# A two-layer graph network with a mixture of experts: edges counted per half group, work moved between VectorE and ScalarE, a weight load moved

### What is the reference?

```python
dst = jnp.minimum((1250 * jax.random.uniform(key, (40000,)) ** 2.0).astype(jnp.int32), 9999)
_o = jnp.argsort(dst, stable=True)
src = src[_o]
dst = dst[_o]
...
x_norm = layer_norm(x, norm_g, norm_b)
out1 = gat_conv(x_norm, src, dst, W1, a_src1, a_dst1, b1, H1, C1, N)
out2 = gat_conv(out1, src, dst, W2, a_src2, a_dst2, b2, H2, C2, N)
combined = jnp.concatenate([x, out2], axis=-1)
return combined @ Wu + bu
```

### What does the change do?

- The smallest and largest target are found per half group (columns 0 and 1, columns 2 and 3 of each group), and each half has its own base. The span goes from 40 to 20 targets, so a one-hot key has 200 columns instead of 400; a group's products are two blocks of 200 columns, added one after the other, each with its base in a register.
- The fourth of a group's source tiles is made by VectorE with a comparison; ScalarE makes three.
- The rows of x are normalised by ScalarE (Identity with scale and bias); VectorE only finds the scale and the shift, and the shift is kept for graph_attention, which no longer computes it.
- W2 is loaded during the counting, into a tile held for both stages.
- The general loop goes by windows of 20 targets. The diff has no line of the host's part.

```diff
@@ -27,7 +27,9 @@
 CHUNK = 4
 GROUPS = 80
 LISTED = GROUPS + 1
-WIN = 40
+HALVES = 2
+SPAN = CHUNK // HALVES
+WIN = 20
 KEYS = T * WIN
 PAD_SRC = 4095
 NEG = -3.0e38
...
@@ -119,11 +121,13 @@
         inside = sb("inside", [P, LIST])
         shift = sb("shift", [P, LIST])
         column_ids = sb("column_ids", [P, KEYS], F16)
-        group_hi = sb("group_hi", [P, LISTED])
-        lo = sb("lo", [LISTED, 1])
-        hi = sb("hi", [LISTED, 1])
-        bases = sb("bases", [LISTED, LISTED + 1])
-        base_i = sb("base_i", [1, LISTED + 1], I32)
+        half_hi = sb("half_hi", [P, HALVES, LISTED])
+        lo = sb("lo", [LISTED, HALVES])
+        hi = sb("hi", [LISTED, HALVES])
+        too_wide = sb("too_wide", [LISTED, HALVES])
+        BASES = HALVES * LISTED
+        bases = sb("bases", [LISTED, BASES + 1])
+        base_i = sb("base_i", [1, BASES + 1], I32)
         RING = 4
         hot_src = [sb(f"hot_src{b}", [P, CHUNK, P], BF16) for b in range(RING)]
...
 
         dot = sb("dot", [P, H1, C1])
         flat = dot[:, :, :].rearrange("p k c -> p (k c)")
+        part_i = sb("part_i", [P, 2, LIST], I32)
         src_i, dst_i = flat[:, 0:LIST].bitcast(I32), flat[:, LIST:2 * LIST].bitcast(I32)
-        group_lo = flat[:, 2 * LIST:2 * LIST + LISTED]
-        part_i = sb("part_i", [P, 2, LIST], I32)
+        half_lo = part_i[:, :, :].rearrange("p w n -> p (w n)")[:, 0:BASES].bitcast(F32).rearrange(
+            "p (s g) -> p s g", s=HALVES)
         zeros = keep["h2"][:, :, :].rearrange("p t c -> p (t c)")[:, 0:D]
 
         ps_t = ctx.enter_context(nc.psum_tensor("ps_t", [P, 2, 512], F32))
...
@@ -226,6 +233,7 @@
                     load_x(t)
                 sp.wait_ge(pairs_ready, PER_TILE)
                 sp.dma_start(wu[:, :, :], a["Wu"][0:D, :].rearrange("(k p) n -> p k n", p=P)).then_inc(wu_in, 16)
+                sp.dma_start(w2[:, :, :], a["W2"].rearrange("(k p) n -> p k n", p=P)).then_inc(keep["w2_in"], 16)
...
@@ -273,6 +281,13 @@
                     nc.scalar.activation(std[:, 1:2], mean_var[:, t, 1:2], ACT.Sqrt, bias=eps_twice[:, 0:1],
                                          scale=1.0 + EPS).then_inc(std_ready, 1)
 
+                def normalise(t):
+                    act.wait_ge(scale_ready, t + 1)
+                    if t >= 2:
+                        act.wait_ge(turned, t - 1)
+                    nc.scalar.activation(x0[t % 2][:, :], acc[:, t, :], ACT.Identity, bias=x_shift[:, t:t + 1],
+                                         scale=rstd[:, t, 0:1]).then_inc(x0_ready, 1)
+
...
@@ -280,12 +295,12 @@
 
                 def sources(hot_s, g, signal, count):
 
-                    for c in range(CHUNK):
+                    for c in range(CHUNK - 1):
                         last = nc.scalar.activation(hot_s[:, c, :], column_ids[:, 0:P], ACT.Abs,
                                                     bias=src_r[:, ds(g * CHUNK + c, 1)], scale=-1.0)
                     last.then_inc(act_step, 1)
                     act.wait_ge(act_step, count)
-                    every = hot_s[:, :, :].rearrange("p c n -> p (c n)")
+                    every = hot_s[:, 0:CHUNK - 1, :].rearrange("p c n -> p (c n)")
                     nc.scalar.activation(every, every, ACT.Relu, bias=ones[:, 0:1], scale=-1.0).then_inc(signal, 1)
...
                 for g in range(2):
                     sources(hot_src[g], g, sources_ready, g + 1)
                 roots(0)
+                normalise(0)
...
@@ -305,11 +321,13 @@
                             if g >= 2:
                                 act.wait_ge(pairs_ready, g - 1)
                             sources(hot_src[(g + 2) % RING], g + 2, sources_ready, g + 3)
+                        if slot == 3 and t + 1 < T:
+                            normalise(t + 1)
                         if slot == 7 and t + 1 < T:
                             take_turned(x0_t[(t + 1) % 2], t + 2)
...
-                wide = act.value_load(base_i[0:1, LISTED:LISTED + 1], min_val=0, max_val=LISTED)
+                wide = act.value_load(base_i[0:1, BASES:BASES + 1], min_val=0, max_val=BASES)
                 with act.If(wide > 0):
                     with act.Fori(0, NP // WIN) as w:
...
                 pe.wait_ge(range_found, 1)
-                nc.tensor.transpose(ps_c[0:LISTED, 0, 0:P], group_lo, ident[:, :])
-                nc.tensor.transpose(ps_c[0:LISTED, 0, P:2 * P], group_hi[:, :], ident[:, :]).then_inc(range_turned, 1)
-                pe.wait_ge(base_found, 2)
-                nc.tensor.matmul(ps_c[:, 1, 0:LISTED + 1], ones[0:LISTED, :], bases[:, :], start=True,
+                for n, ends in enumerate((half_lo, half_hi[:, :, :])):
+                    for half in range(HALVES):
+                        col = (HALVES * n + half) * P
+                        last = nc.tensor.transpose(ps_c[0:LISTED, 0, col:col + P], ends[:, half, :], ident[:, :])
+                last.then_inc(range_turned, 1)
+                pe.wait_ge(base_found, HALVES + 1)
+                nc.tensor.matmul(ps_c[:, 1, 0:BASES + 1], ones[0:LISTED, :], bases[:, :], start=True,
                                  stop=True).then_inc(base_spread, 1)
 
-                def pair_products(b, out):
+                def pair_products(b, out, halves):
+
                     for c in range(CHUNK):
-                        last = nc.tensor.matmul(out[:, 0:KEYS], hot_src[b][:, c, :], hot_key[b][:, c, :],
-                                                start=(c == 0), stop=(c == CHUNK - 1))
+                        half = c * halves // CHUNK
+                        last = nc.tensor.matmul(out[:, half * KEYS:(half + 1) * KEYS], hot_src[b][:, c, :],
+                                                hot_key[b][:, c, :], start=(c == 0), stop=(c == CHUNK - 1),
+                                                skip_group_check=True)
                     return last
 
...
                         if g >= RING:
-                            pe.wait_ge(pairs_added, g - RING + 1)
-                        pair_products(g % RING, ps_c[:, g % RING, :]).then_inc(pairs_ready, 1)
+                            pe.wait_ge(pairs_added, HALVES * (g - RING + 1))
+                        pair_products(g % RING, ps_c[:, g % RING, :], HALVES).then_inc(pairs_ready, 1)
...
                 with pe.If(wide > 0):
                     with pe.Fori(0, NP // WIN) as w:
                         with pe.Fori(0, GROUPS) as g:
                             pe.wait_ge(gen_keys, w * GROUPS + g + 1)
                             pe.wait_ge(gen_src, w * GROUPS + g + 1)
-                            pair_products(0, ps_c[:, 0, :]).then_inc(gen_pairs, 1)
+                            pair_products(0, ps_c[:, 0, :], 1).then_inc(gen_pairs, 1)
...
@@ -402,30 +426,35 @@
                 nc.vector.tensor_scalar(part_i[:, 0, :], src_i, P - 1, None, ALU.bitwise_and).then_inc(dve_step, 1)
                 nc.vector.tensor_scalar(part_i[:, 1, :], src_i, 7, None, ALU.logical_shift_right).then_inc(dve_step, 1)
                 dve.wait_ge(dve_step, step.up(3))
-                grouped = dst_f[:, :].rearrange("p (g c) -> p g c", c=CHUNK)
-                nc.vector.tensor_reduce(group_lo, grouped, AX_X, ALU.min)
-                nc.vector.tensor_copy(src_r[:, :], part_i[:, 0, :])
-                nc.vector.tensor_reduce(group_hi[:, :], grouped, AX_X, ALU.max).then_inc(range_found, 1)
+                in_halves = dst_f[:, :].rearrange("p (g s c) -> p s g c", s=HALVES, c=SPAN)
+                nc.vector.tensor_copy(src_r[:, :], part_i[:, 0, :]).then_inc(dve_step, 1)
                 nc.vector.tensor_scalar(src_j[:, :], part_i[:, 1, :], float(WIN), None, ALU.mult).then_inc(dve_step, 1)
-                dve.wait_ge(dve_step, step.up())
+                nc.vector.tensor_reduce(half_hi[:, :, :], in_halves, AX_X, ALU.max)
+                dve.wait_ge(dve_step, step.up(2))
+                nc.vector.tensor_reduce(half_lo, in_halves, AX_X, ALU.min).then_inc(range_found, 1)
                 nc.vector.tensor_tensor(keys[:, :], src_j[:, :], dst_f[:, :], ALU.add).then_inc(dve_step, 1)
                 dve.wait_ge(range_turned, 1)
-                nc.vector.tensor_reduce(lo[:, :], ps_c[0:LISTED, 0, 0:P], AX_X, ALU.min).then_inc(dve_step, 1)
-                nc.vector.tensor_reduce(hi[:, :], ps_c[0:LISTED, 0, P:2 * P], AX_X, ALU.max).then_inc(dve_step, 1)
+                turned_ends = ps_c[0:LISTED, 0, :].rearrange("g (e s p) -> g e s p", e=2, s=HALVES)
+                nc.vector.tensor_reduce(lo[:, :], turned_ends[:, 0, :, :], AX_X, ALU.min).then_inc(dve_step, 1)
+                nc.vector.tensor_reduce(hi[:, :], turned_ends[:, 1, :, :], AX_X, ALU.max).then_inc(dve_step, 1)
                 dve.wait_ge(dve_step, step.up(3))
                 nc.vector.tensor_scalar(lo[:, :], lo[:, :], float(NP - WIN), None, ALU.min).then_inc(dve_step, 1)
                 dve.wait_ge(dve_step, step.up())
                 nc.vector.tensor_tensor(hi[:, :], hi[:, :], lo[:, :], ALU.subtract).then_inc(dve_step, 1)
```

(89 more changed lines are left out.)

### What did one profiled run look like?

The page is one execution under the profiler, slowest core; times in us unless marked ns, Lnnn a source line. Parts: engine busy times, 40 slices in busy tenths (PEclk is TensorE's granted clock), DMA queues, the critical chain, the costliest instruction groups (busy, mean ns, idle before and its releaser), DMA issues. The chain is left out here.

```text
span 1511.3 us, 24068 instructions
## 1 busy us (share of the span) xinstructions
PE 1265.2 (84%) x7020; PEld 1118.7 (74%) x7021; DVE 901.6 (60%) x1706; ACT 509.4 (34%) x1008; POOL 591.1 (39%) x483
## 2 busy tenths in 40 slices
PE   5877777879998597879999993887899999999960
PEld 3433335569998386669999993887899999999960
DVE  5888888968885795547775551333343444444445
ACT  5777871157772285321211110111111111111110
POOL 4000000000000000660017756889887763547885
PEclk9999999989999889979999996999999999999985
DMA  5577200201100100882349957666766653545558
GB/s 197 202 293 293 111 2 21 70 1 36 36 0 1 69 3 16 263 291 95 124 159 397 341 190 245 211 218 214 226 221 211 205 187 117 181 157 173 175 196 280
DMA packets 100775, 242.87 MB, mean 161 GB/s; under 512 B 11681, under 2 KB 45355, under 8 KB 99948
## 3 DMA queue, kind: packets, MB, share of 16 engines
q1 hardware_dynamic: 67532, 137.53, 27.3%
q10 hardware_dynamic: 26784, 73.15, 13.8%
q0 software_dynamic: 6400, 31.46, 6.0%
HBM read 156.32 MB, written 85.78 MB: 160 GB/s over the span
## 5 line engine op out<-in xcount | busy, mean ns | idle before, releaser
L1447 POOL TENSOR_TENSOR w_lo<-raw,w_hi 128x768 fp32r<-128x768 f32 x162 | 301.1, 1859 | 176.4 <-PE banks L1605 94.8
L1605 PE MATMUL banks<-w_hi,x_hi 128*128 (+1 forms) x828 | 294.7, 356 | 51.6 <-POOL w_lo L1447 51.6
L1744 ACT CAST x_hi<-banks 128x384 fp32r<-128x384 f32 x140 | 67.3, 481 | 644.1 <-issue 193.0
L1605 PE MATMUL banks<-w_hi,x_lo 128*128 (+1 forms) x828 | 283.1, 342 | 0.0
L1605 PE MATMUL banks<-w_lo,x_hi 128*128 (+1 forms) x828 | 282.5, 341 | 0.0
L851 PE MATMUL banks_a<-h,weights 128*128 128x194 f32 (+1 forms) x1200 | 185.2, 316 | 27.1 <-DVE weights L995 26.5
L851 PEld LDWEIGHTS banks_a<-h,weights 128*128 128x128 f32 x1200 | 182.7, 195 | 33.3 <-DVE weights L995 28.6
L1605 PEld LDWEIGHTS banks<-w_hi,x_hi 128*128 128x128 f32 x828 | 160.4, 194 | 53.2 <-issue 53.2
L1605 PEld LDWEIGHTS banks<-w_lo,x_hi 128*128 128x128 f32 x828 | 160.2, 193 | 0.0
L1605 PEld LDWEIGHTS banks<-w_hi,x_lo 128*128 128x128 f32 x828 | 159.3, 192 | 0.0
L1431 POOL TENSOR_SCALAR w_hi<-raw 128x768 fp32r<-128x768 f32 x162 | 144.7, 893 | 8.1 <-DMA raw<-in_sWu 8.1
(11 more groups left out here) (243 smaller groups left out, 2119.0 us busy)
## 6 DMA issues: line engine op xcount, KB each, us to landing
list_dram<-h SPq DMA_DIRECT2D x5, 4608.0 KB, 13.8
x_row<-list_dram ACTq DMA_DIRECT2D x52, 384.0 KB, 3.7
raw<-in_gWg SPq DMA_DIRECT2D x96, 192.0 KB, 2.6
raw<-in_gWu SPq DMA_DIRECT2D x96, 192.0 KB, 3.1
raw<-in_gWd SPq DMA_DIRECT2D x48, 384.0 KB, 3.3
y_dram<-y ACTq DMA_DIRECT2D x48, 384.0 KB, 2.9
y_dram<-h SPq DMA_DIRECT2D x5, 1536.0 KB, 17.2
shift_rows<-shift_dram SPq DMA_DIRECT2D x6, 1280.0 KB, 5.8
```

The costliest lines, as they stand in the source:

```text
L1447: nc.gpsimd.tensor_tensor(w_lo[:, b, q * D:(q + 1) * D], r, hi.bitcast(F32), ALU.subtract).then_inc(piece_cut, 1)
L1605: last = nc.tensor.matmul(ps[:, 0:I], rows[b][:, k, :], piece(buffer, w, k, which * I, I), start=(k == 0 and m == 0), stop=(k == KD - 1 an ...
L1744: nc.scalar.copy(x_hi[b][:, 3 * part:3 * part + 3, :], ps_x[:, 0:I]).then_inc(x_hi_ready, 1)
```

### How long did it take before?

| what | value |
|---|---|
| time, median of 3 (lowest to highest) | 1507.14 us (1506.5 to 1512.32) |
| the profiled execution's own time | 1513.0 us |
| its span | 1511.3 us |
| mean granted TensorE clock | 0.94 |
| busy share: PE, PEld, DVE, ACT, POOL | 84%, 74%, 60%, 34%, 39% |

### What was predicted before the run?

The general loop was taken to decide, a chain through three engines: 5,120 turns of 4.0 us, 20,500 us, on top of about 1,500 us, gave 22,000 us, range 15,500 to 29,500.

### Faster or slower?

The changed kernel took 18,968.9 us (median of 4 runs, 18,964.58 to 18,970.14) against 1,506.8 us before: a ratio of 12.58 (95% interval 12.55 to 12.61). The general loop ran.

The account below looks back on a forecast made before the run.

Parts of the forecast that it names:

- The step from the data to the flag: Counting stage: 512 of 40,000 edges span about 32u targets, 20 or more from u = 0.63, setting the too-wide flag.
- The turn: General loop: one pass of a chain through three engines, 4.0 us, made 5,120 times.
- The work in a row: One general-loop turn without overhead: 1.49 us on ScalarE plus perhaps 1.1 us on TensorE and VectorE, 2.6 us.
- a gap of 1.37 us: Wait for issue alone before the change, taken as 1.4 us of registers, semaphores and branches per general-loop turn.
- TensorE's products and VectorE's add: General-loop turn: up to 0.85 us and 0.57 us, perhaps 1.1 us together at half the width.
- The other side: Halves hold 256 consecutive edges, general loop skipped: about 1,490 us, or near 1,560 us; faster 0.2, same 0.08.
- two register loads per group: Counting loop, general loop skipped: each load as costly as 1.37 us could bring the kernel near 1,560 us.
- shorter VectorE work: General loop skipped: shorter VectorE and ScalarE work plus the earlier load give about 1,490 us.
- The earlier load of the second weights: Behind the counting: the change can end the 9.8 us wait for the second weights.

### Why was the prediction right, and where its terms were off?

**The main cause.** The changed kernel is 12.6 times as slow because its halves are too wide and its general loop runs: 64 windows of 20 targets times 80 groups, 5,120 turns of 3.36 us. The host still gives partition p the edges 4p to 4p + 3 of a group, so the two columns of a half reach over all 512 edges of the group, as wide as the group itself. With the host's order changed alone, so that a half is 256 consecutive edges, the kernel took 1,568.82 us instead of 18,968.9; with the unchanged kernel's flag forced, its general loop ran too and it took 13,152.52 us. In spans: 17,404.4 us (17,690.5 - 286.1, the start of the next stage with and without the loop) go to the loop and 60.5 us to a slower counting stage; the stages behind it were 7.8 us shorter in these two executions, which is within the spread of the runs before (1,504.0 to 1,512.32 us). Together (17,404.4 + 60.5 - 7.8) that is the measured 17,457.1 us between the two (18,968.4 - 1,511.3).

**The step from the data to the flag held.** The forecast read from the order of the edges and from the targets' law (1250 u squared) that 512 edges span some 32u targets, 20 and more from u = 0.63 on. The loop's 5,120 adds, out of 5,280 in the profile, show the flag set.

**The turn was forecast at 4.0 us and took 3.36 us.** The work in a row was sized at 2.6 us and measured 2.78 (0.98 + 0.61 on ScalarE, 0.82 on TensorE, 0.37 on VectorE). The term that was mis-sized is the rest: 1.4 us were taken for registers, semaphores and branches, from a gap of 1.37 us in which VectorE waited for issue alone; the links of the loop measured 0.58 us together. In that gap VectorE's queue reads the base of the add out of memory into a register, 0.84 us for the load itself; the general loop adds at w x 20, worked out from its counter, and reads no such register. 5,120 x (4.0 - 3.36) = 3,280 us is about the difference between 22,000 and 18,969 us. The starts of 64 windows, some 2.5 us each (a turn that opens a window takes 5.86 us), were not in the sum and take 160 us of that back.

**The matmuls did not get cheaper in the loop.** The forecast put TensorE's products and VectorE's add, 0.85 + 0.57 = 1.42 us before, at perhaps 1.1 us together with half the columns; they took 0.82 + 0.37 = 1.19 us. The add gained 0.20 us, the four products of 200 columns only 0.03. The granted clock in the loop was 0.50 throughout, the 1.2 GHz level, with TensorE busy for 24% of it (4,217.8 of 17,392 us). In the counting loop, at a place with a granted clock of 1.00, the same four took 0.52 us. The 0.30 us between them, times 5,120, is an estimated 1,540 us. The Trainium skill says in "TensorE: Matmul & The Clock Gate", Part 1, that the gate has two levels, 1.2 and 2.4 GHz, set by how busy the array has been lately; the loop's 0.50 is the lower of these two.

**The other side, and the part of it that was right.** The forecast's alternative was that the loop is skipped: 1,490 us from shorter VectorE and ScalarE work, or near 1,560 us if two register loads per group cost too much. With consecutive halves the second came true: 1,568.82 us. That it hit is in part luck, for a second load at the 1.37 us that the forecast named would be 80 x 1.37 = 110 us, and the whole counting stage lost 60.5 us. With one load instead of two the counting stage ended 56.0 us earlier (at 230.1 instead of 286.1 us), and the waits for issue fell from 58.7 to 16.5 us. A register load with its steps holds VectorE's queue for 0.52 us by the medians. In a plain group, one with nothing but the counting in it, two of them ran from 122.0 to 123.2 us, with the gaps between, and outlasted the tiles that VectorE makes meanwhile (122.08 to 123.05 us); such a group took 2.13 us where it had taken 1.41 us. Of the 61 us by which the stage from 30 us on is longer, 8.9 us are more work of VectorE (169.8 us busy against 160.9 us), the remainder is idle time. So the "shorter VectorE work" was wrong for itself: 320 key tiles of 200 columns took 64.8 us against 80.7 us at 400 columns, but the 80 source tiles that VectorE took over add 19.3 us, and 160 adds of 200 columns took 58.8 us against 45.7 us for 80 of 400. Halving a key tile from 400 to 200 columns saved 315 - 266 = 49 ns, a sixth of its time. The Trainium skill tells of this in "VectorE: DVE Perf Modes", section "The TRN2 errata": operations that read from SBUF pay a fixed extra cost per instruction, so many small tiles pay it many times. The trace agrees: half the columns left 266 of 315 ns.

**ScalarE's relief shows no gain.** It made three tiles of sources instead of four and normalised the rows, and then waited longer for VectorE: with consecutive halves ScalarE was busy 133.0 of the 256.0 us from 30 us on to the end of the counting, before the change 151.4 of 195.0 us, and its waits for VectorE's row statistics grew from 30.6 to 66.0 us. The relief was not undone by itself, so this is read from the busy times.

**The earlier load of the second weights was worth less than its wait.** The forecast took the 9.8 us that the first product behind the counting had waited for these weights as something that the change can end. With consecutive halves that product still waited 9.0 us, now for the stage to begin; what went away is the 3.9 us by which it began later than the stage's first long VectorE instruction. The stages behind the counting were 6.8 us shorter in that profiled run (1,278.9 against 1,285.7 us), but whole runs of one kernel differ by some 6 to 8 us, and by the medians (1,568.82 - 1,508.8 = 60.0 us against 60.5 us lost in the counting) hardly anything is gained. The load was not undone by itself, so its share stays open.

### What carries over to other kernels?

A guarded slow path is part of a change's price: when a bound is tightened, work out from the data and their layout whether the guard still holds, since here one reshape on the host decided between 1,569 and 18,969 us. A half along the columns isn't a half of the edges unless the layout makes it one. And splitting a step in two doubles its fixed costs, the register load ahead of it above all: here the second load of each of 80 groups made the stage 56 us longer.

### What was not expected of the hardware?

Two register loads ahead of an add cost far more than two times the exposed part of one: the waits for issue were 9.1 us in 80 groups before, 16.5 us with one load after the change, and 58.7 us with two. The profile lists these loads on VectorE's queue: 0.31 us each by the median, up to 1.02 us, and 0.21 us for the two steps behind it. One such load of 0.52 us fits beside the 0.97 us of tiles that VectorE makes meanwhile in a plain group (122.08 to 123.05 us); two, with the gaps between, end behind them, at 123.2 us, and the add began at 123.42 us.

In the general loop three engines hand over to each other in 0.58 us per turn, far below the 1.4 us that were allowed for, with loop counters on all three and register addresses on ScalarE and VectorE. And a slow loop is slow for TensorE too: with 24% of the time busy it stayed at a granted clock of 0.50 for 17,392 us.
